# A decoder layer on one core: attended heads scaled on another engine, a bias carried by the matrix engine, and new order tables

## The chip, the cores and the metric

The kernel runs on one core of a Trainium2 chip. The core has a matrix engine (TensorE, PE in the profile; its weight loads are PEld), VectorE (DVE), ScalarE (ACT) and GpSimd (POOL); SyncE (SP) issues nearly all DMAs. Each engine works through its own queue in order; engines wait for each other by semaphores. PSUM is TensorE's output memory, eight banks of 128 x 512 fp32; GpSimd works on SBUF alone here. The metric is device time in microseconds (us), the median of several runs.

## The reference

For 64 sequences of 256 tokens of width 256, with a context of 120 tokens each:

```
x = x + selfattn(layernorm(x))         # 16 heads of 16, causal, ALiBi bias on the scores
x = x + crossattn(layernorm(x), ctx)   # 16 heads of 16, keys and values from ctx
x = x + tanh(layernorm(x) @ F0 @ F1 @ F2 + bias_ffn)
```

Projections have weights of 256 x 256 and a bias; softmax is exact, in fp32.

## The kernel before, in words

One sequence is worked in steps named by kind. The kernel is a software pipeline: in step t, work of the sequences t-2 to t+2 is mixed on all engines. The order of each engine's steps is written out in the table ORDER: an entry (kind, offset, part) means "this part of this kind, for sequence t + offset". `walk` unrolls the steps -2 to 5, loops over 6 to 61 two at a time (the context of two sequences is prepared together, so CTX_T, XK, XK_SAVE and LOAD_CTX come only in even steps), and unrolls the rest to 65.

The kinds of one sequence, in their order of data:

- LN1, LN2, LN3: layer norms. VectorE takes the moments (lines 969, 973), GpSimd makes the factors and normalises (lines 1125 to 1139). LN1_T, LN2_T, LN3_T: transposes on TensorE (line 530), then a split into a high part (ScalarE, line 772) and a rest (VectorE, line 925), as products are made in three fp32r matmuls per tile.
- Q, K, XQ, XK (line 546), V, OUT_PROJ, XOUT_PROJ, FFN (line 560), XV (line 571): projections. The feed-forward's three weights are multiplied ahead of the loop, so FFN is one projection. Twelve matmuls of 256 columns each (XV six).
- Q, K, XQ, XK are written in a high part and a rest to q_nat and k_nat, and SyncE stacks them into q_stack, k_stack, xq_stack, xk_stack by three DMAs each (Q_STACK, K_STACK, XQ_STACK, XK_STACK).
- MAX (12 banks, lines 599 and 605) and XMAX (8 banks, line 617): scores in bf16, whose negated row maxima VectorE reduces (lines 951, 959). MAX_T, XMAX_T: they are transposed (line 625), copied by ScalarE (line 826) and stacked by DMA (MAX_STACK, XMAX_STACK).
- SCORE (16, lines 633 and 634) and XSCORE (8, line 643): transposed scores, less the maxima; ScalarE takes exponentials into probs (lines 789, 798).
- ATTEND, XATTEND (two parts each, lines 657, 661, 675): probabilities times values, heads as rows. A column of ones beside the values gives the sums. On VectorE they have four parts: two turn the banks into `turned` (line 995), the third takes the reciprocal of the sums (line 1004) and multiplies (line 1006, into `normed`), the fourth turns back into `out_t` (line 1011).
- OUT_T, XOUT_T: high part of out_t by ScalarE (line 805), rest by GpSimd (line 1158). Then OUT_PROJ and XOUT_PROJ, and VectorE's residual adds (lines 1047, 1053). X_BIAS and RES_BIAS: GpSimd adds their biases to x_in and res (line 1150).
- FFN: VectorE adds the bias out of PSUM into chain_n (line 1059), ScalarE takes tanh in place (line 832), GpSimd adds it to res (line 1164), SyncE stores.

PSUM banks: three for maxima, two for scores, one for attends, two ("misc") for everything else, each ring taken in TensorE's order. Before a step takes a bank, it waits for the semaphore in GIVEN_BACK of the step that held it: `take_bank`. LN2_T takes the bank that V held, OUT_PROJ in odd steps that of FFN. The reciprocal is written into the attend bank that has been turned already, so that bank is given back by the multiply.

## Time and profile before

| | |
|---|---|
| median of 3 runs | 2281.48 us (2278.8 to 2284.31) |
| profiled execution: its own time, its span | 2281.68 us, 2280.0 us |
| granted TensorE clock over the span | 0.984 of 2.4 GHz, 1.00 in the loop |
| busy share: PE, DVE, ACT, POOL | 90%, 80%, 55%, 38% |
| DMA: share of the 16 engines, rate | 42%, 107 GB/s |

The profiled execution's own time is the time of that one execution; the span goes from its first to its last instruction. Busy time of an engine is not the same as being what ends last; for that the chain and the waits are read.

### The profile page before, as it was taken

The numbers are of one execution on the slowest core, as the hardware profiler recorded it, in microseconds if no ns is written. First come the engines' busy times: TensorE is split into PE (matmuls) and PEld (weight loads), VectorE is DVE, ScalarE is ACT, GpSimd is POOL, SyncE is SP. The second block draws the span as 40 slices with busy tenths as digits, with TensorE's granted clock in tenths as the row PEclk, the third lists the DMA queues.
The fourth block names the chain that finished last, engine by engine and source line by source line (L and its number), as shares of the span: only waits on it lengthen the run. The fifth ranks groups of instructions, "written<-read, shape, count | busy, mean of one in ns | idle before, by whom it ended". The sixth has DMA issues, their size and how long they took to land.

```text
span 2280.0 us, 63391 instructions
## 1 busy us (share of the span) xinstructions
PE 2047.2 (90%) x20552; PEld 1708.4 (75%) x20552; DVE 1819.7 (80%) x3584; ACT 1242.6 (55%) x2682; POOL 874.4 (38%) x1500
## 2 busy tenths in 40 slices
PE   3799999999999999999999999999999999999985
PEld 2577777777777777778777777777877777777773
DVE  4478888888888888888888888888888888888873
ACT  2255555555555555555555555555555555555551
POOL 3124334434433433443443343343344334334332
PEclk9799999999999999999999999999999999999997
DMA  7334344344344344434434434443443443444430
GB/s 138 89 104 113 105 115 115 103 115 113 102 116 109 103 115 109 113 102 113 123 102 116 104 102 116 114 109 104 118 115 103 112 113 102 116 107 110 105 90 24
DMA packets 165321, 244.81 MB, mean 107 GB/s; under 512 B 20128, under 2 KB 88464, under 8 KB 162200
## 3 DMA queue, kind: packets, MB, share of 16 engines
q1 hardware_dynamic: 163612, 244.21, 42.0%
q8 instruction: 27, 0.44, 0.1%
q10 hardware_dynamic: 1664, 0.01, 0.1%
q14 instruction: 18, 0.15, 0.0%
HBM read 53.13 MB, written 33.56 MB: 38 GB/s over the span
## 4 chain that ended last, share of the span: by engine, by line
PE 65%; POOL 10%; issue 9%; DVE 8%; ACT 4%; SPq 2%; DMA 2%; POOLq 1%; DVEq 0%; ACTq 0%
PE ps_misc L560 13%; PE ps_misc L546 12%; PE ps_attend L657 6%; PE ps_max L617 5%; PE ps_score L634 5%; PE ps_score L643 5%; PE ps_max L605 4%; PE ps_score L633 3%; POOL chain_t L1158 3%; PE ps_attend L675 3%; PE ps_attend L661 2%; DVE maxima_and_ident L951 2%; PE ps_misc L530 2%; POOL rstd_LN L1128 2%; PE ps_max L599 2%
## 5 line engine op out<-in xcount | busy, mean ns | idle before, releaser
L789 ACT ACTIVATE probs<-ps_score 128x384 f32<-128x384 f32 x1024 | 470.7, 493 | 279.3 <-PE ps_score L634 273.3
L951 DVE TENSOR_REDUCE maxima_and_ident<-ps_max 128x2 f32<-128x512 f32 (+1 forms) x768 | 480.6, 674 | 17.1 <-PE ps_max L605 13.0
L959 DVE TENSOR_REDUCE maxima_and_ident<-ps_max 128x4 f32<-128x480 f32 x512 | 316.0, 649 | 35.5 <-PE ps_max L617 32.9
L633 PE MATMUL ps_score<-q_stack,k_stack 128*128 128x128 f32 x1024 | 282.1, 276 | 66.8 <-ACT probs L789 59.4
L798 ACT ACTIVATE probs<-ps_score 120x512 f32<-120x512 f32 x512 | 293.4, 594 | 55.8 <-PE ps_score L643 43.9
L634 PE MATMUL ps_score<-q_stack,k_stack 128*128 128x256 f32 x1024 | 314.0, 335 | 0.0
L1164 POOL TENSOR_TENSOR res<-res,chain_n 128x512 f32<-128x512 f32 x64 | 82.0, 1281 | 580.9 <-ACT chain_n L832 580.9
L633 PEld LDWEIGHTS ps_score<-q_stack,k_stack 128*128 128x128 f32 x1024 | 195.5, 191 | 131.0 <-ACT probs L789 82.5
L643 PE MATMUL ps_score<-xq_stack,xk_stack 128*120 128x256 f32 x1024 | 231.7, 319 | 33.6 <-ACT probs L798 19.6
L1125 POOL TENSOR_SCALAR ve<-mv_LN 128x2 f32<-128x2 f32 x192 | 36.7, 191 | 538.3 <-DVE mv_LN L973 515.3
L1158 POOL TENSOR_TENSOR chain_t<-turned,chain_t 128x512 fp32r<-128x512 f32 x128 | 163.3, 1276 | 138.9 <-ACT chain_t L805 138.9
L643 PEld LDWEIGHTS ps_score<-xq_stack,xk_stack 128*120 128x120 f32 x1024 | 146.5, 185 | 85.5 <-ACT probs L798 55.7
L995 DVE STREAM_TRANSPOSE turned<-ps_attend 128x512 f32<-128x512 f32 x256 | 181.8, 710 | 27.5 <-PE ps_attend L661 17.5
L634 PEld LDWEIGHTS ps_score<-q_stack,k_stack 128*128 128x128 f32 x1024 | 196.3, 192 | 0.0
L605 PE MATMUL ps_max<-k_stack,q_stack 127*128 127x256 bf16 x1024 | 184.5, 281 | 7.0 <-DVE maxima_and_ident L951 7.0
L617 PE MATMUL ps_max<-xk_stack,xq_stack 127*128 127x120 bf16 x2048 | 167.7, 218 | 4.4 <-DMA xq_stack<-q_nat 2.7
L925 DVE TENSOR_TENSOR chain_t<-ps_misc,chain_t 128x512 fp32r<-128x512 f32 x128 | 88.5, 691 | 94.3 <-ACT chain_t L772 94.3
L657 PE MATMUL ps_attend<-probs,v_aug 128*32 128x256 f32 x2048 | 162.3, 384 | 1.1 <-ACT probs L789 1.1
L1139 POOL TENSOR_SCALAR chain_n<-res,rstd_LN,nmr_LN 128x256 f32<-128x256 f32 x256 | 140.3, 555 | 31.7 <-POOL nmr_LN L1134 31.7
L1128 POOL TENSOR_TENSOR rstd_LN<-ve,half 128x2 f32<-128x2 f32 x192 | 135.0, 703 | 16.0
L675 PE MATMUL ps_attend<-probs,xv_aug 120*32 120x256 f32 x2048 | 138.6, 388 | 1.0 <-ACT probs L798 1.0
L826 ACT ACTIVATE neg_rows<-ps_misc 32x128 fp32r<-32x128 f32 x128 | 34.3, 268 | 185.7 <-PE ps_misc L625 185.6
(148 smaller groups left out, 5131.1 us busy)
## 6 DMA issues: line engine op xcount, KB each, us to landing
k_stack<-k_nat SPq DMA_DIRECT2D x192, 256.0 KB, 3.8
q_stack<-q_nat SPq DMA_DIRECT2D x192, 256.0 KB, 5.0
xq_stack<-q_nat SPq DMA_DIRECT2D x192, 256.0 KB, 3.7
xk_stack<-scr_xk SPq DMA_DIRECT2D x192, 128.0 KB, 3.0
x_in<-in_x SPq DMA_DIRECT2D x64, 256.0 KB, 2.7
scr_xk<-k_nat SPq DMA_DIRECT2D x32, 512.0 KB, 2.9
out_y<-res SPq DMA_DIRECT2D x64, 256.0 KB, 2.2
ctx_in<-in_ctx SPq DMA_DIRECT2D x32, 240.0 KB, 3.3
```

Source lines behind the costliest of these rows:

```text
L546: mm = pe.matmul(bk[:, m, :], wt[w][:, k, m * P:(m + 1) * P], src_t(h, k), start=(k == 0 and n == 0), stop=(k == NB - 1 and n == 2))
L560: mm = pe.matmul(bk[:, m, :], src_t(h, k)[:, m * P:(m + 1) * P], wt[w][:, k, :], start=(k == 0 and n == 0), stop=(k == NB - 1 and n == 2))
L605: mm = pe.matmul(two[:, j, :], narrow(qs[0:SHIFT, h, P:T]), narrow(ks[0:SHIFT, h, :]), start=True, stop=True)
L617: mm = pe.matmul(bk[:, j * C:(j + 1) * C], narrow(xq_stack[0:SHIFT, h, qb * P:(qb + 1) * P]), narrow(xk_stack[0:SHIFT, b % 2, h, 0:C]), st ...
L633: pe.matmul(bk[:, P:T], ks[:, h, P:T], qs[:, h, P:T], start=True, stop=True)
L634: pe.matmul(bk[:, T:2 * T], ks[:, h, 0:P], qs[:, h, :], start=True, stop=True)\
L643: mm = pe.matmul(bk[0:C, j * T:(j + 1) * T], xk_stack[:, b % 2, h, 0:C], xq_stack[:, h, :], start=True, stop=True)
L657: pe.matmul(bk[32 * j:32 * j + 32, at:at + T], v_aug[b % 2][:, 0, h * VW:h * VW + 32], probs[:, h, P:3 * P], start=True, stop=False, skip_ ...
L789: act.activation(probs[:, h, :], bank_of("SCORE", i, b, h)[:, P:4 * P], ACT.Exp)\
L798: act.activation(probs[0:C, 2 * u:2 * u + 2, 0:T], blocks(bank_of("XSCORE", i, b, u))[0:C], ACT.Exp).then_inc(sem("xprobs_ready"), 1)
L951: dve.tensor_reduce(o, ins, AX.X, ALU.max, negate=True).then_inc(sem("max_taken"), 1)
L959: dve.tensor_reduce(neg_max["x"][:, 4 * g:4 * g + 4, qb], bk, AX.X, ALU.max, negate=True).then_inc(sem("xmax_taken"), 1)
```

## The change

It has three parts. First, the multiply of the attended heads by the reciprocals moves from VectorE to GpSimd. The reciprocals get a tile of their own in SBUF, `shares`, and the attend bank is given back by the second turn. VectorE's third part is the reciprocal alone, its fourth waits for GpSimd. Second, the feed-forward's bias goes into FFN's accumulation: two rows (a high part and a rest, at partitions 64 and 65, made ahead of the loop) times ones, one more matmul per half of the bank; tanh reads the bank itself, and the bank is given back by tanh. To make room, small tiles are put into one (`cols`). Third, the order tables of all engines are new. Cut:

```
@@ ORDER (step t; before -> after) @@
 "SP":  LOAD_X 2 at the end                  -> LOAD_X 1 at the head; LOAD_CTX behind XK_STACK
 "PE" after:
   LN2_T -1; XATTEND -2,1; SCORE 0,1; XQ -1; SCORE 2,3,4; LN1_T 1; SCORE 5,6; XOUT_PROJ -2; K 1; SCORE 7; Q 1;
   XMAX 0; SCORE 8,9; XMAX 1,2; CTX_T 0; XMAX 3; SCORE 10,11; ATTEND 0,0; SCORE 12; XMAX 4; SCORE 13; XMAX 5;
   SCORE 14; XMAX 6; SCORE 15; LN3_T -2; XMAX 7; ATTEND 0,1; XMAX_T -1; MAX 0,1; FFN -2; MAX 2,3,4; XSCORE 0; XK 0;
   MAX 5; XSCORE 1; XV 0; XSCORE 2; MAX 6,7,8; OUT_PROJ 0; XSCORE 3,4; MAX 9,10,11; XSCORE 5; XATTEND -1,0;
   XSCORE 6; V 1; MAX_T 1; XSCORE 7
 "PE" before, where it differs most:
   SCORE 2,3; LN1_T 1; SCORE 4,5; XOUT_PROJ -2; SCORE 6,7; K 1; SCORE 8; XMAX 0,1,2; SCORE 9,10; Q 1; ...
   ATTEND 0,1; XMAX_T -1; FFN -2; MAX 0,1,2; XK 0; XSCORE 0,1; ... MAX 7; OUT_PROJ 0; MAX 8,9; XSCORE 5; XV 0;
   XATTEND -1,0; XSCORE 6; MAX 10,11; V 1; MAX_T 1; XSCORE 7
 "ACT": XQ, XOUT_T, SCORE 2, 3, 4, LN1_T     -> XQ, SCORE 2, XOUT_T, SCORE 3, 4, LN1_T;
        SCORE 9, 10, Q                       -> SCORE 7, 8, 9, Q
 "DVE" after:
   XATTEND -2 part 0; LN2_T -1; XATTEND -2 parts 1,2,3; XQ -1; LN1_T 1; XOUT_PROJ -2; LN3 -2; K 1; XMAX 0..3; Q 1;
   CTX_T 0; ATTEND 0 part 0; XMAX 4..7; LN3_T -2; ATTEND 0 parts 1,2; MAX 0,1; ATTEND 0 part 3; MAX 2..5; XK 0;
   MAX 6,7,8; OUT_PROJ 0; LN2 0; MAX 9,10,11; LN1 2
 "DVE" before, where it differs:
   ATTEND 0 parts 1,2; FFN -2; ATTEND 0 part 3; MAX 0..4; XK 0; MAX 5,6,7; OUT_PROJ 0; MAX 8; LN2 0; MAX 9,10,11;
   XATTEND -1 part 0; LN1 2
 "POOL": RES_BIAS -2, LN3 -2, FFN -2, OUT_T 0, LN2 0, X_BIAS 1, LN1 2, XOUT_T -1
      -> OUT_T -1, RES_BIAS -2, LN2 -1, LN1 1, XATTEND -2, X_BIAS 1, XOUT_T -2, LN3 -2, ATTEND 0, FFN -2
```

```diff
-    "FFN": ("ffn_taken", 1), "XV": ("xv_taken", 1),
+    "FFN": ("tanh_done", 1), "XV": ("xv_taken", 1),
...
+        ffn_rows = sb("ffn_rows", [66, D], F32R)
+        ffn_ones = neg_rows[64:66, :].bitcast(F32R)
+        shares = sb("shares", [P, 32])
...
# tokens_out, on TensorE
+                        if kind == "FFN":
+                            mm = pe.matmul(bk[:, m, :], ffn_ones, ffn_rows[64:66, :], start=False, stop=True)
...
# tanh, on ScalarE
-                wait(act, "ffn_taken", 1, i, b, 1)
-                act.activation(chain_n[:, :, :], chain_n[:, :, :], ACT.Tanh).then_inc(sem("tanh_done"), 1)
+                wait(act, "FFN_pe", 1, i, b, 1)
+                act.activation(chain_n[:, :, :], blocks(bank_of("FFN", i, b)), ACT.Tanh)\
+                    .then_inc(sem("tanh_done"), 1)
...
# heads, on VectorE: parts 2 and 3
-                def norm(i, b):
-                    wait(dve, f"{name}_turned", 1, i, b, 1)
...
-                    share = bank_of(kind, i, b, 1)[:, 0:32].unsqueeze(2)
-                    dve.reciprocal(share, pairs[:, :, HD:HD + 1]).then_inc(sem(f"{name}_rsum"), 1)
-                    wait(dve, f"{name}_rsum", 1, i, b, 1)
-                    dve.tensor_tensor(scaled, pairs[:, :, 0:HD], share.to_broadcast([P, 32, HD]), ALU.mult)\
                         .then_inc(sem(taken), 1)
+                def share(i, b):
+                    wait(dve, taken, 2, i, b, 2)
+                    dve.reciprocal(shares[:, :].unsqueeze(2), pairs[:, :, HD:HD + 1])\
+                        .then_inc(sem(f"{name}_shares"), 1)
+
                 def turn_back(i, b):
-                    wait(dve, taken, 2, i, b, 2)
+                    wait(dve, f"{name}_scaled", 1, i, b, 1)
...
-            def ffn_bias(i, b, _):
-                wait(dve, "FFN_pe", 1, i, b, 1)
-                bk = blocks(bank_of("FFN", i, b))
-                dve.tensor_tensor(chain_n[:, :, :], bk,
-                                  bo["ffn"][:, :].unsqueeze(1).to_broadcast([P, NB, D]), ALU.add)\
-                    .then_inc(sem("ffn_taken"), 1)
...
# on GpSimd
+            def scale(name):
+                pairs = turned[:, :, :, :, :].rearrange("p u c e w -> p (u c e) w")
+                scaled = normed[:, :, :, :, :].rearrange("p u c e w -> p (u c e) w")
+
+                def f(i, b, _):
+                    wait(pool, f"{name}_shares", 1, i, b, 1)
...
+                    pool.tensor_tensor(scaled, pairs[:, :, 0:HD],
+                                       shares[:, :].unsqueeze(2).to_broadcast([P, 32, HD]), ALU.mult)\
+                        .then_inc(sem(f"{name}_scaled"), 1)
+                return f
+                "ATTEND": scale("OUT_T"), "XATTEND": scale("XOUT_T"),
```

The two rows are made ahead of the loop by one small DMA, one ScalarE copy and three small VectorE instructions.

## Rows read from the trace of the kernel before

**Rows 1.** Busy time in one loop period: engine, busy us, instructions; clock, DMA.

```profile
1003.23:1070.38 67.15, 62.41 (x642) 52.30 (x641) 56.10 (x112) 38.41 (x84) 26.80 (x46) 1.00 0.42 110
```

**Rows 2.** The chain that ended last, one period: start us, us, what.

```profile
1004.95 0.25 PE ps_attend L661 x8
...
1011.70 1.43 PE ps_misc L560 x12
...
1025.69 1.70 PE ps_misc L560 x12
...
1038.46 0.22 PE ps_attend L661 x8
...
1053.20 0.63 PE ps_misc L530 x4
...
1059.79 1.70 PE ps_misc L560 x12
```

**Rows 3.** Timeline of TensorE: start us, us, line, operation [idle before it <- releaser].

```profile
1011.45 0.37 PE L560 MATMUL ps_misc<-w_o_hi,chain_t 128*128 128x256 f32 x1
...
1016.24 0.37 PE L560 MATMUL ps_misc<-w_v_hi,self_t 128*128 128x256 f32 x1
...
1018.86 0.66 PE L530 MATMUL ps_misc<-maxima_and_ident,chain_n 128*128 128x128 f32 x4 [0.60 <-ACT v_aug L811]
...
1022.64 0.22 PE L633 MATMUL ps_score<-q_stack,k_stack 128*128 128x128 f32 x1
...
1023.11 0.60 PE L530 MATMUL ps_misc<-maxima_and_ident,self_n 128*128 128x128 f32 x4
1024.71 0.33 PE L633 MATMUL ps_score<-q_stack,k_stack 128*128 128x128 f32 x1 [1.00 <-ACT probs L789]
```

**Rows 4.** Timeline of VectorE.

```profile
1005.98 0.36 DVE L1004 RECIPROCAL ps_attend<-turned 128x32 f32<-128x32 f32 x1
...
1007.58 0.70 DVE L1011 STREAM_TRANSPOSE turned<-normed 128x512 f32<-128x512 f32 x1
1008.20 4.83 DVE L951 TENSOR_REDUCE maxima_and_ident<-ps_max 128x4 f32<-128x512 f32 x8
...
1020.79 0.70 DVE L995 STREAM_TRANSPOSE turned<-ps_attend 128x512 f32<-128x512 f32 x1
...
1022.65 0.71 DVE L1011 STREAM_TRANSPOSE turned<-normed 128x512 f32<-128x512 f32 x1
```

**Rows 5.** Timeline of ScalarE.

```profile
1023.65 0.63 ACT L805 ACTIVATE chain_t<-turned 128x512 fp32r<-128x512 f32 x1
```

**Rows 6.** Timeline of GpSimd.

```profile
1009.64 1.28 POOL L1158 TENSOR_TENSOR chain_t<-turned,chain_t 128x512 fp32r<-128x512 f32 x1
...
1024.36 1.27 POOL L1158 TENSOR_TENSOR chain_t<-turned,chain_t 128x512 fp32r<-128x512 f32 x1 [1.38 <-ACT chain_t L805]
```

**Rows 7.** Groups by shape: busy us, mean ns | idle before, releasers.

```profile
L1158 POOL TENSOR_TENSOR chain_t<-turned,chain_t 128x512 fp32r<-128x512 f32 x128 | 163.3, 1276 | 138.9 <-ACT chain_t L805 138.9
...
L560 PE MATMUL ps_misc<-w_ffn_hi,chain_t 128*128 128x256 f32 x512 | 109.2, 296 | 2.2 <-DVE chain_t L925 2.2
...
L1006 DVE TENSOR_TENSOR normed<-turned,ps_attend 128x512 f32<-128x512 f32 x128 | 87.9, 686 | 4.4
...
L1059 DVE TENSOR_TENSOR chain_n<-ps_misc,bias_ffn 128x512 f32<-128x512 f32 x64 | 43.7, 682 | 6.1 <-PE ps_misc L560 6.1
```

**Rows 8.** Timeline of VectorE, ahead of the loop.

```profile
31.06 6.72 DVE L894 TENSOR_SCALAR bias_q<-bias_q 128x2 f32<-128x2 f32 x1 [6.81 <-DMA bias_xv<-in_b_xv]
```

**Rows 9.** Timeline of GpSimd, ahead of the loop.

```profile
34.25 3.51 POOL L1115 MEMSET xk_stack<- 128x4096 f32 x1
```

**Rows 10.** Timeline of VectorE, Q's rest.

```profile
1033.17 0.88 DVE L934 SCALAR_TENSOR_TENSOR q_nat<-ps_misc,bias_q,q_nat 128x256 fp32r<-128x256 f32 x2
```

**Rows 11.** The page, DMA issues: count, KB each, us to landing.

```profile
q_stack<-q_nat SPq DMA_DIRECT2D x192, 256.0 KB, 5.0
...
x_in<-in_x SPq DMA_DIRECT2D x64, 256.0 KB, 2.7
```

110 lines of the change are left out of this document (65 added, 45 removed).

## The prediction

> **What bounds the kernel now.** I read the page first, for the span: 2280.0 us, in a profiled execution of 2281.68 us, which is 0.2 us above the median of the runs shown (2281.48) and is what the sum is made against. Then busy time by stretch: the loop repeats every two sequences (the context is prepared for pairs), and one such period, 67.15 us, holds 62.41 us of TensorE, 56.10 of VectorE, 38.41 of ScalarE and 26.80 of GpSimd [rows 1]. Busy TensorE is not TensorE at its peak: twelve projection matmuls that follow each other take 1.43 us, 0.12 each, though each is booked at 0.30 [rows 2, 7]. So the next view was the chain that ended last. It lies on TensorE for most of the period and leaves it at a few places; I cut a step there in three, by three starts on TensorE [rows 2, 3].
>
> A is the end of the second self-attend (its last piece starts at 1004.95 and lasts 0.25: 1005.20). Stretch 1 goes from A to LN2_T, stretch 2 from LN2_T to the cross output projection XOUT_PROJ, stretch 3 from there to the next A. In the step without XK they are 1018.86 - 1005.20 = 13.66, 1025.69 - 1018.86 = 6.83 and 1038.68 - 1025.69 = 12.99 us, together 33.48. In the step with XK: 1053.20 - 1038.68 = 14.52, 1059.79 - 1053.20 = 6.59, and what is left of 67.15: 12.56 [rows 1, 2, 3].
>
> What ends last in each: at the end of stretch 1 LN2_T waits 0.60 us for ScalarE's copy of V's bank [rows 3]; V came late, because the maxima and the output projection before it waited for VectorE. In the timeline of VectorE the reader is to see that it works without a gap from the second turn of the heads through eight maxima, 0.60 us apart [rows 4]. In stretch 2 TensorE waits for exponentials (1.00 us at 1024.71) and then for the heads: turn, reciprocal, scaling, turn back, ScalarE's copy, GpSimd's rest, projection [rows 3, 4, 5, 6]. In stretch 3 TensorE has hardly a gap.
>
> **Part 1: scaling on GpSimd.** Two VectorE multiplies of 0.686 us a step go, and two GpSimd tensor_tensors of the same 128x512 elements come [rows 7]. No row has this shape (32 runs of 16 elements against one repeated number), so I bound it: from below VectorE's own 0.69, from above twice GpSimd's two-input row of 1.276, so 2.55. I take 1.28, as that row is the same engine, element count and operand number; 0.08 us for each hand-over, which is what separates ScalarE's copy from GpSimd's rest (1023.65 + 0.63 = 1024.28, and 1024.36) [rows 5, 6].
>
> Reciprocal to turn back then takes 0.36 + 0.08 + 1.28 + 0.08 = 1.80 us. It was 1007.58 - 1005.98 = 1.60 in the self heads, where the feed-forward's add stood between, and 1.12 to 1.13 in the cross heads (the reciprocal starts 0.74 after 1020.79, the turn back at 1022.65) [rows 4].
>
> **Part 2: the bias on TensorE.** The VectorE add (0.682 us) goes, and tanh reads the bank itself. Two matmuls of 256 columns come: 0.12 us each at the pace of the projection, 0.24 in all; the upper bound is 0.30 each with nothing overlapped, 0.60 [rows 7]. I take 0.24, as the neighbours are of the same width.
>
> **Stretch 1, in the new order.** The turn ends where it did. VectorE: reciprocal at 1005.98 (0.36 long), MAX 0 and MAX 1 from about 1006.37, 0.60 each, free at 1007.58; the turn back waits for GpSimd until 1005.98 + 1.80 = 1007.78. The third maximum starts at about 1008.40, where before the first one started (1008.20): VectorE is two maxima ahead, 1.2 us, less 0.2 [rows 4]. What hides the scaling is those two maxima; without them the turn back would cost 1.2 us more. ScalarE copies the heads at about 1008.5; tanh has ended by then, and GpSimd's add of it ends at about 1009.56, so the rest runs from 1009.56, against 1009.64 before [rows 6]: a tie. OUT_PROJ, which now follows MAX 8 and not MAX 7, waits for that maximum's bank: it starts at about 1011.15, 0.3 before 1011.45. From OUT_PROJ to V it was 1016.24 - 1011.45 = 4.79 us. XV (six matmuls, 0.71) and one maximum leave that piece and two cross scores enter it; a maximum or a score is 512 columns, 0.24 at the projections' pace: 4.79 - 0.71 + 0.24 = 4.32. V starts at 1015.47, 0.77 sooner [rows 3]. LN2_T keeps its 2.62 us behind V. With XK in the stretch the same walk gives 0.7 less. Mean: -0.75 us a step. The normalisation's moments (LN2, then the next LN1) come to VectorE no later than before, and the next input, whose load waits for the residual and takes 2.7 us [rows 11], lands as LN1 is due, 3 us after it.
>
> **Stretch 2.** From LN2_T: second cross turn at 1.93 as before, reciprocal 2.68, turn back 2.68 + 1.80 = 4.48 (before 3.79), ending at 5.19. ScalarE had the heads' copy behind XQ's two halves at 4.79; now it stands behind one exponential more and starts at 5.23, ends 5.86; GpSimd's rest 5.94 to 7.22, XOUT_PROJ at 7.28 [rows 4, 5, 6]. Of the scaling's 0.69 us, part was hidden by ScalarE: +0.45 against 6.83, +0.69 against 6.59, mean +0.57. GpSimd is free in time: its LN1 ends 0.2 us before the reciprocal, and the bias add behind the scaling ends before the copy. XQ's rest on VectorE is queued behind the turn back, 0.5 us later; the stack it feeds is read only 6 us after.
>
> **At nothing.** FFN's bank is now held until tanh has read it, not until the add; its next user, XV or OUT_PROJ, comes 3 us later at the least. The attend bank is free a reciprocal and a multiply sooner, and its next fill is 9 us off. SyncE's LOAD_X moves from the end of one step to the head of the next, which is the same place behind XK_SAVE; XK_STACK, LOAD_CTX and MAX_STACK queue behind it, and the transposed maxima that MAX_STACK takes come some 4 us after the residual that LOAD_X waits for.
>
> **Stretch 3.** It holds one score less (SCORE 6 now precedes XOUT_PROJ): -0.24 us, as two take 1023.11 - 1022.64 = 0.47 [rows 3].
>
> Sum: -0.75 + 0.57 - 0.24 = -0.42 us a step. From 150 to 2150 us are some 60 full steps: -25 us. Three small VectorE instructions and a copy are added ahead of the loop, some +1. So 2281.7 - 24 = 2258 us.
>
> A rule that speaks against part 1 has a row. A VectorE tensor_scalar of 128x2 took 6.72 us and ended at 37.78; GpSimd's third memset ended at 34.25 + 3.51 = 37.76 [rows 8, 9]. The Trainium skill (SBUF — State Buffer, section "SBUF: two separate sides") calls the pair of ports that both engines share an exclusive lock, held for a whole instruction; the trace agrees for that shape. The reciprocal, which wrote to PSUM, now reads and writes SBUF. Should it be held as that one was, it would wait for the last half of LN1's normalisation (0.55 us; a whole 128x512 add there takes 1.28).
>
> **The rivals.**
> (a) Slower: the scaling is dear. Stretch 2 carries each further microsecond in full, as only 0.2 us is hidden there. At 1.28 + 24/60 = 1.68 us the gain is gone; at 2.55 the time is 2258 + 60 x 1.27 = 2334; half way, 2296. For it: the odd shape. Against: the two-input row holds 1.276 on the same engine.
> (b) No change: MAX 0 now precedes FFN, so it wants q_stack 1.43 us sooner. Q's rest ended at 1034.05, 4.6 us ahead of A [rows 10]; Q's stacking takes 5.0 us to land at the median [rows 11], which FFN covered before. A wait of 0.4 us in each step behind A, passed on through FFN and tanh to OUT_PROJ, gives 2258 + 24 = 2282. Against: Q's matmuls move up, and MAX 4 behind it waits for VectorE anyway.
> (c) No change: the lock on the reciprocal, 0.28 us at the mean of a wait up to 0.555: 2258 + 17 = 2275, at worst 2291.
> (d) More gain: stretch 2 does not grow, since the exponentials are better placed and hide the scaling, or because the scaling costs 0.7: -0.99 us x 60 = -59, 2223.
>
> **Chances.** Forecast 0.48 (its own range 2242 to 2274, a third of a step's sum either way being unsure), (d) 0.14, (b) 0.10, (c) 0.05, (a) 0.23. A change of 0.2%, 4.6 us, is about what a measurement of this kernel tells from none: faster 0.62, same 0.15, slower 0.23. The range must reach from (d) to past the middle of (a): 2220 to 2303.
>
> **What would show it.** Right: scaling of 1.2 to 1.4 us on GpSimd in the lines; stretch 1 shorter by 0.6 to 0.9, stretch 2 longer by 0.4 to 0.7, stretch 3 shorter by 0.1 to 0.4; VectorE busy 2 us less a step. Wrong: scaling over 1.68 us, a wait of the maxima on q_stack's transfer, a reciprocal over 0.5 us, or the two bias matmuls at over 0.3 us each in the pace of the line.

## The result, and the profile after

| | before | after |
|---|---|---|
| median (runs) | 2280.57 us (4) | 2324.47 us (4; 2323.53 to 2330.7) |
| profiled execution, span | 2281.68, 2280.0 us | 2330.7, 2329.0 us |
| busy: PE, DVE, ACT, POOL | 2047, 1820, 1243, 874 us | 2101, 1721, 1220, 1010 us |

The ratio is 1.0194, 95% interval 1.0179 to 1.0208: slower by 1.9%. The forecast was 2258 us, in a range of 2220 to 2303. The change does what it says, and VectorE has 99 us less to do, yet the loop is longer. One period of it, from A to the second A behind it (length, busy time of PE, PEld, DVE, ACT, POOL with counts, granted clock, DMA; it answers to [rows 1]):

```profile
1029.37:1097.48 68.11, 63.84 (x645) 53.53 (x645) 52.93 (x105) 37.68 (x83) 31.04 (x50) 1.00 0.42 109
```

Two steps take 68.11 us in place of 67.15, with VectorE at 52.93 in place of 56.10.

The groups by shape first: the moved multiply on GpSimd, the new bias matmuls with their weight loads, and the reciprocal (they answer to [rows 7] and to the reciprocal of [rows 4]).

```profile
L1185 POOL TENSOR_TENSOR normed<-turned,shares 128x512 f32<-128x512 f32 x128 | 135.6, 1059 | 498.1 <-DVE shares L1028 495.9
L575 PE MATMUL ps_misc<-ffn_rows,neg_rows 2*128 2x256 f32 x128 | 49.4, 386 | 0.0
L1028 DVE RECIPROCAL shares<-turned 128x32 f32<-128x32 f32 x128 | 45.3, 354 | 4.4
L575 PEld LDWEIGHTS ps_misc<-ffn_rows,neg_rows 2*128 2x128 f32 x128 | 23.6, 185 | 17.5 <-issue 0.9
```

The multiply takes 1.06 us, cheaper than the 1.28 of the forecast, and the reciprocal 0.354, against 0.362 before: neither is what went wrong. What the bias matmuls cost isn't in their mean of 386 ns, since a busy TensorE is booked with overlap; it is in the starts. TensorE of the changed kernel, in the step without XK (start, us, line, operation; as [rows 3]):

```profile
1030.19 0.40 PE L612 MATMUL ps_max<-k_stack,q_stack 127*128 127x128 bf16 x4 [0.56 <-DMA q_stack<-q_nat]
...
1030.57 0.37 PE L571 MATMUL ps_misc<-w_ffn_hi,chain_t 128*128 128x256 f32 x1
...
1031.25 0.28 PE L571 MATMUL ps_misc<-w_ffn_hi,chain_t 128*128 128x256 f32 x1
1031.46 0.38 PE L575 MATMUL ps_misc<-ffn_rows,neg_rows 2*128 2x256 f32 x1
1031.77 0.39 PE L571 MATMUL ps_misc<-w_ffn_hi,chain_t 128*128 128x256 f32 x1
...
1032.68 0.38 PE L575 MATMUL ps_misc<-ffn_rows,neg_rows 2*128 2x256 f32 x1
1032.99 0.40 PE L618 MATMUL ps_max<-k_stack,q_stack 127*128 127x256 bf16 x2
...
1036.35 0.39 PE L571 MATMUL ps_misc<-w_o_hi,chain_t 128*128 128x256 f32 x1
...
1043.33 0.65 PE L538 MATMUL ps_misc<-maxima_and_ident,chain_n 128*128 128x128 f32 x4 [0.67 <-ACT v_aug L826]
...
1050.61 0.39 PE L571 MATMUL ps_misc<-w_xo_hi,chain_t 128*128 128x256 f32 x1
```

Two things are to be seen. MAX 0 waits 0.56 us for the stacked Q. And the line of matmuls, 0.12 us apart elsewhere, breaks at each bias matmul: 0.21 from its neighbour to it, 0.31 from it to the next. The feed-forward takes 1032.99 - 1030.57 = 2.42 us, and MAX 2, which stands behind it, comes late. The same stretch on VectorE, ScalarE and GpSimd (as [rows 4, 5, 6]):

```profile
1030.18 0.35 DVE L1028 RECIPROCAL shares<-turned 128x32 f32<-128x32 f32 x1
1030.63 1.29 DVE L979 TENSOR_REDUCE maxima_and_ident<-ps_max 128x4 f32<-128x512 f32 x2
1031.83 0.70 DVE L1033 STREAM_TRANSPOSE turned<-normed 128x512 f32<-128x512 f32 x1
1033.43 0.69 DVE L979 TENSOR_REDUCE maxima_and_ident<-ps_max 128x2 f32<-128x512 f32 x1 [0.90 <-PE ps_max L618]
```

```profile
1033.10 0.60 ACT L847 ACTIVATE chain_n<-ps_misc 128x512 f32<-128x512 f32 x1 [3.08 <-PE ps_misc L575]
1033.59 0.62 ACT L820 ACTIVATE chain_t<-turned 128x512 fp32r<-128x512 f32 x1
```

```profile
1030.62 1.06 POOL L1185 TENSOR_TENSOR normed<-turned,shares 128x512 f32<-128x512 f32 x1 [6.88 <-DVE shares L1028]
1033.77 1.28 POOL L1192 TENSOR_TENSOR res<-res,chain_n 128x512 f32<-128x512 f32 x1 [2.10 <-ACT chain_n L847]
1035.00 1.29 POOL L1173 TENSOR_TENSOR chain_t<-turned,chain_t 128x512 fp32r<-128x512 f32 x1
```

A, the end of the second self-attend, is at 1029.37 here. Up to the turn back all is as the forecast walked it: the two maxima at A + 1.26 (forecast 1.17), the turn back at 2.46 (2.58). The third maximum was due at 3.20 and starts at 4.06, after 0.90 us of waiting for MAX 2. Tanh, too, waits for the feed-forward; the heads' copy stands behind it, and the rest on GpSimd behind tanh's add: 5.63 where the forecast had 4.36. OUT_PROJ starts at 6.98, 0.06 behind the end of that rest; the forecast had 5.95, the kernel before 6.25. LN2_T comes at 13.96; the walk of this step had 12.89, the kernel before 13.66. That this isn't one step's accident shows in VectorE's largest group over the whole span (the idle time before it, and its releasers, stand at the end). First the kernel before, then the changed one:

```profile
L951 DVE TENSOR_REDUCE maxima_and_ident<-ps_max 128x2 f32<-128x512 f32 (+1 forms) x768 | 480.6, 674 | 17.1 <-PE ps_max L605 13.0 <-PE ps_max L599 3.9
```

```profile
L979 DVE TENSOR_REDUCE maxima_and_ident<-ps_max 128x2 f32<-128x512 f32 (+1 forms) x768 | 481.3, 679 | 69.9 <-PE ps_max L618 59.7 <-PE ps_max L612 3.5
```

VectorE's maxima waited 13.0 us in all for those matmuls before, and wait 59.7 now: (59.7 - 13.0)/64 = 0.73 us a step more.

The steps by stretch, medians over 23 steps of each kind, all taken from the starts on TensorE. Here stretches 1 and 3 are cut at the first matmul of the second self-attend, some 1.5 us ahead of A; their differences are not touched by that.

| us | without XK: 1, 2, 3 | with XK: 1, 2, 3 |
|---|---|---|
| before | 15.21, 6.83, 11.48 | 16.01, 6.59, 11.02 |
| after | 15.48, 7.54, 11.30 | 16.19, 6.97, 10.91 |
| difference | +0.27, +0.71, -0.18 | +0.18, +0.38, -0.11 |

Mean of the differences: stretch 1 +0.23, stretch 2 +0.55, stretch 3 -0.15, together +0.63 us a step. The forecast was -0.75, +0.57, -0.24.

### The profile page after: what moved, and what is told of

Same layout as the page of the kernel before. It is cut to its first block, busy times and chain, and to the rows that moved or that the text cites. A ratio compares the mean times of both kernels' runs of the same rounds, so it can differ in the third digit from the quotient of the medians.

```text
span 2329.0 us, 63506 instructions
## 1 busy us (share of the span) xinstructions
PE 2101.3 (90%) x20680; PEld 1754.5 (75%) x20680; DVE 1720.5 (74%) x3396; ACT 1220.3 (52%) x2683; POOL 1009.6 (43%) x1628
## 4 chain that ended last, share of the span: by engine, by line
PE 67%; DMA 11%; DVE 6%; issue 5%; ACT 5%; POOL 4%; SPq 2%; ACTq 0%; DVEq 0%; POOLq 0%
PE ps_misc L571 17%; PE ps_misc L554 14%; DMA q_stack<-q_nat 7%; PE ps_max L618 5%; PE ps_score L656 4%; PE ps_attend L688 4%; PE ps_score L647 4%; POOL chain_t L1173 4%; PE ps_max L630 3%; DMA q_stack<-neg_rows 3%; PE ps_score L646 3%; PE ps_max L612 3%; PE ps_attend L670 3%; PE ps_misc L584 2%; PE ps_misc L575 2%
## 5 line engine op out<-in xcount | busy, mean ns | idle before, releaser
L979 DVE TENSOR_REDUCE maxima_and_ident<-ps_max 128x2 f32<-128x512 f32 (+1 forms) x768 | 481.3, 679 | 69.9 <-PE ps_max L618 59.7
L646 PE MATMUL ps_score<-q_stack,k_stack 128*128 128x128 f32 x1024 | 293.2, 286 | 68.4 <-ACT probs L804 56.5
L1185 POOL TENSOR_TENSOR normed<-turned,shares 128x512 f32<-128x512 f32 x128 | 135.6, 1059 | 498.1 <-DVE shares L1028 495.9
L647 PE MATMUL ps_score<-q_stack,k_stack 128*128 128x256 f32 x1024 | 320.1, 337 | 0.0
L1140 POOL TENSOR_SCALAR cols<-cols 128x2 f32<-128x2 f32 x192 | 36.8, 192 | 495.8 <-DVE cols L1001 473.7
L656 PE MATMUL ps_score<-xq_stack,xk_stack 128*120 128x256 f32 x1024 | 222.9, 311 | 1.2 <-ACT probs L813 0.9
L630 PE MATMUL ps_max<-xk_stack,xq_stack 127*128 127x120 bf16 x2048 | 184.8, 220 | 2.2 <-DMA xq_stack<-q_nat 2.0
L1154 POOL TENSOR_SCALAR chain_n<-res,cols 128x256 f32<-128x256 f32 x256 | 140.3, 555 | 31.8 <-POOL cols L1149 31.8
L1033 DVE STREAM_TRANSPOSE turned<-normed 128x512 f32<-128x512 f32 x128 | 90.7, 709 | 77.8 <-POOL normed L1185 76.6
L795 ACT ACTIVATE k_nat<-ps_misc,bias_k 128x256 fp32r<-128x256 f32 x128 | 53.7, 471 | 179.9 <-PE ps_misc L554 179.9
L1143 POOL TENSOR_TENSOR cols<-cols 128x2 f32<-128x2 f32 x192 | 134.0, 698 | 16.0
```

What stands on the lines that cost most here:

```text
L630: mm = pe.matmul(bk[:, j * C:(j + 1) * C], narrow(xq_stack[0:SHIFT, h, qb * P:(qb + 1) * P]), narrow(xk_stack[0:SHIFT, b % 2, h, 0:C]), st ...
L646: pe.matmul(bk[:, P:T], ks[:, h, P:T], qs[:, h, P:T], start=True, stop=True)
L647: pe.matmul(bk[:, T:2 * T], ks[:, h, 0:P], qs[:, h, :], start=True, stop=True)\
L656: mm = pe.matmul(bk[0:C, j * T:(j + 1) * T], xk_stack[:, b % 2, h, 0:C], xq_stack[:, h, :], start=True, stop=True)
L979: dve.tensor_reduce(o, ins, AX.X, ALU.max, negate=True).then_inc(sem("max_taken"), 1)
```

## The experiments

The kernel before, timed beside them, had a median of 2279 to 2280 us throughout. The edits are cut, and of the order tables only lines that change are shown, against the kernel that the text names. Falls of the granted clock inside the loop are counted from the profiled execution; the kernel before has none, the changed one two.

### The bias matmul

**No bias matmul**, in the changed kernel; its output lacks the feed-forward's bias.

```diff
-                        if kind == "FFN":
-                            mm = pe.matmul(bk[:, m, :], ffn_ones, ffn_rows[64:66, :], start=False, stop=True)
```

> The changed kernel without its two bias matmuls in the feed-forward (the bias is left out of the output). Theory B (the two-row matmuls cost about 0.46 us each, 0.93 a step, on the path of the first stretch): 0.6 to 0.9 us a step less, some 62 steps, 2270 to 2287 us. Theory W (the maxima stand ahead of the feed-forward's projection and wait for the stacked Q): only 0.24 us a step less, 2308 to 2314. Theory S (the scaling on GpSimd): the same, 2308 to 2314.

Measured: 2301.84 us, ratio 1.0088 (1.0059 to 1.0116). Stretch 1 is 14.67 and 15.40 us, 0.81 and 0.79 less than after, for two matmuls that were forecast at 0.24. But the time is 23 us less and not 49, so that it lies in none of the ranges: this kernel has 22 falls of the clock in its loop (below).

**The bias over all 128 rows**, the same result: 126 more rows of zeros, and a column of ones as weights.

```diff
-        ffn_rows = sb("ffn_rows", [66, D], F32R)
+        ffn_rows = sb("ffn_rows", [P, D], F32R)
...
-                            mm = pe.matmul(bk[:, m, :], ffn_ones, ffn_rows[64:66, :], start=False, stop=True)
+                            mm = pe.matmul(bk[:, m, :], ffn_ones[:, :].to_broadcast([P, P]), ffn_rows[:, :],
+                                           start=False, stop=True)
```

> The changed kernel with the bias matmul over all 128 rows: a column of ones repeated as weights, and the bias tile filled with zeros outside its two rows. The result is the same. If the dear part is that the operands lie in two rows only, each bias matmul falls to the pace of its neighbours, 0.12 us, so 0.69 us a step less: 2280 to 2290. If any thirteenth matmul with other weights costs this much, no change: 2320 to 2328. Theories W and S without B: 2320 to 2328.

Measured: 2296.2 us, 1.0073 (1.0049 to 1.0098), 14 falls. Stretch 1 is 14.90 and 15.52 us: 0.62 less than after at the mean, with the same matmuls of 64 times as many rows. The time stays 6 us above the first expectation, and the kernel is not faster than before.

**The bias alone**: the orders of before, the multiply on VectorE, and two rows.

```diff
 "DVE":
-        ("FFN", -2, 0), ("ATTEND", 0, 3), ("MAX", 1, 0), ("MAX", 1, 1), ("MAX", 1, 2),
+        ("ATTEND", 0, 3), ("MAX", 1, 0), ("MAX", 1, 1), ("MAX", 1, 2),
```

> The orders of the kernel before and the multiply on VectorE, with only the feed-forward's bias as two rows on TensorE and tanh read from PSUM. The feed-forward on TensorE grows by about 0.9 us a step, and VectorE loses an add of 0.68 us a step between the reciprocal and the turn back. If the matmuls lie on the path: 2295 to 2335 us. If VectorE's saving pays for them: 2270 to 2290 us. Theory R expects no drop of the clock in the loop.

Measured: 2305.53 us, 1.0116 (1.0089 to 1.0143), no fall. So with the two rows the kernel is some 27 us slower even without the new orders, although VectorE's add is gone. (As in the changed kernel, the reciprocals stand in `shares` and the attend bank is given back by the second turn, here and in the kernels made from it.) TensorE's weight loads show why (start, us). Here, with two rows:

```profile
1150.11 0.19 PEld L571 LDWEIGHTS ps_misc<-w_ffn_hi,chain_t 128*128 128x128 f32 x1
1150.43 0.18 PEld L575 LDWEIGHTS ps_misc<-ffn_rows,neg_rows 2*128 2x128 f32 x1
1150.73 0.19 PEld L571 LDWEIGHTS ps_misc<-w_ffn_hi,chain_t 128*128 128x128 f32 x1
1150.84 0.19 PEld L571 LDWEIGHTS ps_misc<-w_ffn_lo,chain_t 128*128 128x128 f32 x1
```

And in the next kernel but one, which has all rows and is otherwise the same:

```profile
1137.32 0.19 PEld L571 LDWEIGHTS ps_misc<-w_ffn_hi,chain_t 128*128 128x128 f32 x1
1137.44 0.19 PEld L575 LDWEIGHTS ps_misc<-ffn_rows,ffn_ones 128*128 128x128 f32 x1
1137.55 0.19 PEld L571 LDWEIGHTS ps_misc<-w_ffn_hi,chain_t 128*128 128x128 f32 x1
```

Loads of 128 rows follow each other in 0.12 us, under the matmuls. The load of two rows starts 0.32 us behind the one before it, and the next load of 128 rows 0.30 us behind that: neither lies under the matmul ahead of it as the others do. The Trainium skill (TensorEngine Tiling (Array Packing), section "Key Properties") says that changing between tiling modes drains TensorE. The trace agrees, with those 0.32 and 0.30 us, if two rows count as another mode than 128. That they do is inferred, and no run separates the number of the rows from their place, partitions 64 and 65.

**Two rows, side by side.** If the price is that of the change between kinds, one pair of neighbours pays it once less.

```diff
                     for m in range(NB):
+                        if kind == "FFN" and m == 1:
+                            pe.matmul(bk[:, m, :], ffn_ones, ffn_rows[64:66, :], start=True, stop=False)
...
-                        if kind == "FFN":
+                        if kind == "FFN" and m == 0:
                             mm = pe.matmul(bk[:, m, :], ffn_ones, ffn_rows[64:66, :], start=False, stop=True)
```

> The kernel of e6_bias_alone_old_orders (2305.5 us) with the two bias matmuls side by side: the second starts its block's sum in place of ending it, same result. If the dear thing is each change between operands of 2 rows and of 128: the feed-forward on TensorE 1.8 to 2.1 us in place of 2.36 and 2275 to 2292 us. If each two-row matmul has its own price: 2.3 us and 2300 to 2310 us.

Measured: 2284.63 us, 1.0024 (1.0013 to 1.0036), 21 us less than with two rows apart, from the order of the same matmuls. TensorE:

```profile
1140.53 0.28 PE L573 MATMUL ps_misc<-w_ffn_hi,chain_t 128*128 128x256 f32 x1
1140.74 0.38 PE L577 MATMUL ps_misc<-ffn_rows,neg_rows 2*128 2x256 f32 x1
1140.96 0.28 PE L570 MATMUL ps_misc<-ffn_rows,neg_rows 2*128 2x256 f32 x1
1141.16 0.39 PE L573 MATMUL ps_misc<-w_ffn_hi,chain_t 128*128 128x256 f32 x1
```

0.21 into the pair, 0.22 within, 0.20 out of it: the feed-forward takes 2.13 us (1139.86 to 1141.99), between 2.41 apart and 1.74 with all rows. The weight loads (start, us) show where the pair stops:

```profile
1140.41 0.19 PEld L573 LDWEIGHTS ps_misc<-w_ffn_hi,chain_t 128*128 128x128 f32 x1
1140.74 0.18 PEld L577 LDWEIGHTS ps_misc<-ffn_rows,neg_rows 2*128 2x128 f32 x1
1140.84 0.18 PEld L570 LDWEIGHTS ps_misc<-ffn_rows,neg_rows 2*128 2x128 f32 x1
1141.16 0.19 PEld L573 LDWEIGHTS ps_misc<-w_ffn_hi,chain_t 128*128 128x128 f32 x1
```

The second load of two rows follows the first by 0.10 us; 0.33 and 0.32 lie ahead of the pair and behind it. So the price, 2.13 - 1.74 = 0.39 us for the pair and (2.41 - 1.74)/2 = 0.34 for each alone, is that of the change from one kind to the other and back.

**The bias alone, over all rows**, in the orders of before.

```diff
-                            mm = pe.matmul(bk[:, m, :], ffn_ones, ffn_rows[64:66, :], start=False, stop=True)
+                            mm = pe.matmul(bk[:, m, :], ffn_ones[:, :].to_broadcast([P, P]), ffn_rows[:, :],
+                                           start=False, stop=True)
```

> The orders of the kernel before, the multiply on VectorE, and the feed-forward's bias on TensorE over all 128 rows (the same result). With two rows it took 2305.5 us. If the two-row operands are what is dear (about 0.7 us a step beside operands of 128 rows): 2255 to 2275 us, faster than the kernel before, whose VectorE still adds the bias. If VectorE's time in this stretch decides: 2290 to 2310 us.

Measured: 2274.35 us, 0.9975 (0.9964 to 0.9986), no fall. This beats both kernels: 31 us from two rows against all, and taking the add from VectorE is a gain after all, though a small one (with the reciprocals in `shares`, which no run separates from it). Stretch 1 is 0.38 shorter than before without XK and 0.25 longer with it.

**The same, and XSCORE 0 ahead of XK**, to take away the wait of VectorE in the step with XK.

```diff
 "PE":
-        ("XK", 0, 0), ("XSCORE", -1, 0), ("XSCORE", -1, 1), ("MAX", 1, 3), ("MAX", 1, 4),
+        ("XSCORE", -1, 0), ("XK", 0, 0), ("MAX", 1, 3), ("XSCORE", -1, 1), ("MAX", 1, 4),
 "ACT":
-        ("OUT_T", 0, 0), ("XK", 0, 0), ("XSCORE", -1, 0),
+        ("OUT_T", 0, 0), ("XSCORE", -1, 0), ("XK", 0, 0),
```

> The kernel of e11_bias_alone_all_rows (2274 us) with XSCORE 0 ahead of XK and MAX 3 ahead of XSCORE 1 on TensorE, and XSCORE 0 ahead of XK on ScalarE. In the step with XK VectorE waited 0.41 us for MAX 3 there. If that wait is passed on: 2258 to 2268 us. If it only meets the next wait: 2270 to 2280 us.

Measured: 2279.11 us, 0.9999 (0.9989 to 1.0008). The step with XK got longer still, 34.04 against 33.87 us, and the wait did not go: VectorE waits 0.78 us for MAX 3 there, where it was 0.41. XSCORE 0, which now comes first, waits for the transfer of xq_stack in all 7 steps of 240 us, where it did in 4.

### The multiply on GpSimd

**The multiply back on VectorE**, all else as changed.

```diff
+                    dve.tensor_tensor(scaled, pairs[:, :, 0:HD], shares[:, :].unsqueeze(2).to_broadcast([P, 32, HD]),
+                                      ALU.mult).then_inc(sem(f"{name}_scaled"), 1)
...
-                "ATTEND": scale("OUT_T"), "XATTEND": scale("XOUT_T"),
```

> The changed kernel with the scaling back on VectorE (with its reciprocals in SBUF), all else as changed. Theory S: the second stretch gets its 0.42 us a step back, 2295 to 2302, or more. Theory B: TensorE is late in the first stretch whoever scales; there VectorE has 0.5 to 0.9 us of idle time a step to take its multiply, so the second stretch alone gains: 2298 to 2312. If VectorE is again what ends last in the first stretch: 2324 or more.

Measured: 2365.31 us, 1.0369 (1.0352 to 1.0386), 13 falls: 41 us worse than on GpSimd. That is not the price of the old place alone, as the next kernel shows.

**Only the cross-attended heads back on VectorE**, in the kernel with all rows.

```diff
+                    if name == "XOUT_T":
+                        wait(dve, f"{name}_shares", 1, i, b, 1)
...
+                        dve.tensor_tensor(scaled, pairs[:, :, 0:HD],
+                                          shares[:, :].unsqueeze(2).to_broadcast([P, 32, HD]), ALU.mult)\
+                            .then_inc(sem(f"{name}_scaled"), 1)
...
-                "ATTEND": scale("OUT_T"), "XATTEND": scale("XOUT_T"),
+                "ATTEND": scale("OUT_T"),
```

> The kernel of e2_bias_all_rows (2296 us) with the multiply of the cross-attended heads back on VectorE (the self-attended ones stay on GpSimd; orders as they are). If the hand-over to GpSimd makes stretch 2 longer (forecast: 0.57 us) and with it the drops of the clock: 2250 to 2275 us, few drops. If the new order of stretch 2 makes it longer, whoever multiplies: 2290 us or more and drops as before.

Measured: 2313.6 us, 1.0141 (1.0122 to 1.0159), 13 falls, stretch 2 at 7.70 and 7.57 us, longer than with the hand-over (7.50 and 6.97). The number is within the second expectation, but the reason is neither of the two. VectorE's and GpSimd's timelines, and the multiply's durations (ns: min/median/max):

```profile
1045.83 0.35 DVE L1032 RECIPROCAL shares<-turned 128x32 f32<-128x32 f32 x1
1046.22 1.75 DVE L1038 TENSOR_TENSOR normed<-turned,shares 128x512 f32<-128x512 f32 x1
```

```profile
1046.13 1.29 POOL L1176 TENSOR_TENSOR x_in<-x_in,bias_o 128x512 f32<-128x512 f32 x1
```

```profile
L1038 DVE TENSOR_TENSOR normed<-turned,shares x64: 691/1725/1836, 149.9 to 2299.1; 128x512 f32<-128x512 f32 x64
```

The multiply that took 0.686 in the kernel before [rows 7] takes 1.73: it begins at 1046.22 while GpSimd adds x_in's bias, until 1047.42, and ends 0.55 us behind it. Its second operand was in PSUM before, where 61 of the 128 multiplies ran beside GpSimd and all took 686 to 689 ns; it is in SBUF now. In the first kernel of this pair the 61 multiplies that ran beside GpSimd have a median of 1727 ns, and the 67 others took 691 to 695. The Trainium skill (SBUF — State Buffer, section "SBUF: two separate sides") has a VectorE instruction with two SBUF inputs and a GpSimd one that reads SBUF shut each other out for a whole instruction. The trace agrees with the rule, to 0.14 us: a multiply that began only behind the add would end 0.69 behind it. The reciprocal, with one input, never was held: 352 to 356 ns in all 128 of the changed kernel, 61 of them beside GpSimd. So this lock weighs on both kernels of this pair (in the first the multiply takes 1.18 us at the mean), and neither gives the gain of the move by itself; what stretch 2 would be with the multiply on VectorE in the new order stays open.

**The multiply alone on GpSimd, orders of before.** The bias is VectorE's again.

```diff
 "POOL":
-        ("RES_BIAS", -2, 0), ("LN3", -2, 0), ("FFN", -2, 0), ("OUT_T", 0, 0), ("LN2", 0, 0),
-        ("X_BIAS", 1, 0), ("LN1", 2, 0), ("XOUT_T", -1, 0),
+        ("RES_BIAS", -2, 0), ("LN3", -2, 0), ("ATTEND", 0, 0), ("FFN", -2, 0), ("OUT_T", 0, 0), ("LN2", 0, 0),
+        ("X_BIAS", 1, 0), ("LN1", 2, 0), ("XATTEND", -1, 0), ("XOUT_T", -1, 0),
```

> The orders and the feed-forward bias of the kernel before, and only the multiply by the reciprocals moved to GpSimd (on GpSimd's list behind LN3 for the self-attention and ahead of XOUT_T for the cross-attention). Theory R (the new orders cause the clock drops in the loop, and the two-row matmuls cause most of the rest): no drop to the half level in the loop, and a time of 2262 to 2283 us, since VectorE's 1.28 us multiply is replaced by 1.06 us on GpSimd, partly covered by the feed-forward's add on VectorE. Theory G (more work on GpSimd itself makes the waits that let the clock fall): drops in the loop and 2285 us or more.

Measured: 2418.48 us, 1.062 (1.0601 to 1.0638), 43 falls. **Both parts in the orders of before**, all rows, with the same list on GpSimd:

> Both parts of the change in the orders of the kernel before, the bias matmul over all 128 rows (same result). Theory R: no clock drops in the loop, so it lies below the same kernel in the new orders (2296 us): 2260 to 2285 us. If the old orders are what is bad for the changed kernel: above 2300 us.

Measured: 2414.99 us, 1.0605 (1.0585 to 1.0624), 45 falls. Theory R fell: the old orders are far worse for the moved multiply, as it was placed here. By the price of a fall found below, 1.49 us, the 43 falls are some 64 of the 139 us. GpSimd in the first of the two:

```profile
1005.88 1.09 POOL L1136 TENSOR_SCALAR self_n<-x_in,cols 128x256 f32<-128x256 f32 x2 [0.24 <-POOL cols L1131]
1006.93 1.06 POOL L1167 TENSOR_TENSOR normed<-turned,shares 128x512 f32<-128x512 f32 x1
1009.48 1.28 POOL L1155 TENSOR_TENSOR chain_t<-turned,chain_t 128x512 fp32r<-128x512 f32 x1 [1.49 <-ACT chain_t L808]
```

The reciprocal had ended at 1005.87, and the multiply stands behind LN1 until 1006.93; VectorE's turn back waits 2.15 us. An engine that was 38% busy was not free when the multiply was due; a place ahead of LN1 was not tried.

**The multiply alone, new orders**, the bias added on VectorE behind the turn back.

```diff
-        ("MAX", 1, 0), ("MAX", 1, 1), ("ATTEND", 0, 3), ("MAX", 1, 2), ("MAX", 1, 3), ("MAX", 1, 4),
+        ("MAX", 1, 0), ("MAX", 1, 1), ("ATTEND", 0, 3), ("FFN", -2, 0), ("MAX", 1, 2), ("MAX", 1, 3), ("MAX", 1, 4),
```

> The new orders with only the multiply on GpSimd; the bias is added on VectorE as before (between the turn back and the maxima of group 2), with no bias matmul. Against the kernel without any bias (2302 us) VectorE has 0.68 us a step more: 2295 to 2330 us, with drops of the clock in the loop, if the new orders cause them (theory R); 2265 to 2285 us and no drop, if the matmuls or the missing add cause them.

Measured: 2314.52 us, 1.0155 (1.0138 to 1.0172), 8 falls. Without any bias on TensorE the change is still slower than before.

### Stretch 1 and the order

**The feed-forward ahead of MAX 0 and 1**, and the turn back ahead of them on VectorE.

```diff
-        ("XMAX_T", -1, 0), ("MAX", 1, 0), ("MAX", 1, 1), ("FFN", -2, 0), ("MAX", 1, 2),
+        ("XMAX_T", -1, 0), ("FFN", -2, 0), ("MAX", 1, 0), ("MAX", 1, 1), ("MAX", 1, 2),
...
-        ("MAX", 1, 0), ("MAX", 1, 1), ("ATTEND", 0, 3), ("MAX", 1, 2), ("MAX", 1, 3), ("MAX", 1, 4),
+        ("ATTEND", 0, 3), ("MAX", 1, 0), ("MAX", 1, 1), ("MAX", 1, 2), ("MAX", 1, 3), ("MAX", 1, 4),
```

> The changed kernel with FFN ahead of MAX 0 and MAX 1 again on TensorE, and so the turn back of the self heads ahead of MAX 0 and 1 on VectorE. Theory W: the wait for the stacked Q (0.55 us in every second step) goes and tanh comes 0.5 us sooner: 2295 to 2310. Theory B: the bias matmuls cost what they did, and VectorE now stands idle while GpSimd scales: 2322 to 2345.

Measured: 2356.89 us, 1.0328 (1.0307 to 1.0348), 11 falls, above both expectations. The two maxima do hide the multiply, as the forecast had it: without them VectorE's turn back waits 1.18 us for GpSimd in each step (forecast 1.2). Of that stretch 1 shows 0.31 us a step (MAX 0's wait on Q goes with the same edit); the rest of the 32 us is nine more falls, some 13 us.

**Q copied earlier**, in the kernel with all rows.

```diff
 "ACT":
-        ("SCORE", 1, 7), ("SCORE", 1, 8), ("SCORE", 1, 9), ("Q", 2, 0),
+        ("SCORE", 1, 7), ("Q", 2, 0), ("SCORE", 1, 8), ("SCORE", 1, 9),
 "DVE":
-        ("XMAX", -1, 0), ("XMAX", -1, 1), ("XMAX", -1, 2), ("XMAX", -1, 3), ("Q", 1, 0),
+        ("XMAX", -1, 0), ("XMAX", -1, 1), ("Q", 1, 0), ("XMAX", -1, 2), ("XMAX", -1, 3),
```

> The kernel of e2_bias_all_rows (2296 us) with the copy of Q on ScalarE moved up by two exponentials and its rest on VectorE by two maxima, so that the stacked Q lands about 1 us sooner. Theory Q (the wait of MAX 0 on the stacked Q, 0.5 us in every second step, lies on the path): no such wait and 2274 to 2286 us. If the maxima behind it wait for VectorE anyway: 2290 to 2303 us.

Measured: 2297.48 us, 1.0078 (1.0061 to 1.0094), 12 falls; no gain. The wait of MAX 0 was halved, from 0.5 to 0.3 us in every second step. Stretch 1 without XK is shorter by 0.31 (14.59), but stretch 3 with XK longer by 0.28 (11.20): given back.

**Stretch 1 of the change alone**: the kernel of 2274 us, the self-attended heads on GpSimd, two maxima ahead of the feed-forward.

```diff
 "PE":
-        ("FFN", -2, 0), ("MAX", 1, 0), ("MAX", 1, 1), ("MAX", 1, 2),
+        ("MAX", 1, 0), ("MAX", 1, 1), ("FFN", -2, 0), ("MAX", 1, 2),
 "DVE":
-        ("ATTEND", 0, 3), ("MAX", 1, 0), ("MAX", 1, 1), ("MAX", 1, 2),
+        ("MAX", 1, 0), ("MAX", 1, 1), ("ATTEND", 0, 3), ("MAX", 1, 2),
 "POOL":
-        ("RES_BIAS", -2, 0), ("LN3", -2, 0), ("FFN", -2, 0), ("OUT_T", 0, 0), ("LN2", 0, 0),
+        ("RES_BIAS", -2, 0), ("LN3", -2, 0), ("ATTEND", 0, 0), ("FFN", -2, 0), ("OUT_T", 0, 0), ("LN2", 0, 0),
```

> The kernel of e11_bias_alone_all_rows (2274 us) with only stretch 1 of the change added: the self-attended heads scaled on GpSimd, MAX 0 and MAX 1 ahead of the feed-forward on TensorE and ahead of the turn back on VectorE; the cross-attended heads stay on VectorE and the rest of the order as before. If the forecast's walk of stretch 1 holds (VectorE another 0.7 us ahead): 2244 to 2260 us. Theory Q: MAX 0 waits 0.4 us or more in each step for the stacked Q and eats it: 2266 to 2285 us. If scaling on GpSimd brings nothing in stretch 1: above 2285 us.

Measured: 2355.77 us, 1.0342 (1.0325 to 1.0359), no fall. The time is that of the third case, but the trace has theory Q's wait, three times as long as theory Q put it. TensorE's waits over 240 us (us in all, times, longest):

```profile
PE ps_max L613 <- DMA q_stack<-q_nat: 8.9, 7, 1.5
```

MAX 0 waits 8.9/7 = 1.27 us in each step. **The same, with Q earlier:**

```diff
 "PE":
-        ("K", 1, 0), ("SCORE", 0, 8), ("XMAX", -1, 0), ("XMAX", -1, 1), ("XMAX", -1, 2),
+        ("K", 1, 0), ("SCORE", 0, 8), ("Q", 1, 0), ("XMAX", -1, 0), ("XMAX", -1, 1), ("XMAX", -1, 2),
 "ACT":
-        ("K", 1, 0), ("SCORE", 0, 9), ("SCORE", 0, 10), ("Q", 1, 0),
+        ("K", 1, 0), ("Q", 1, 0), ("SCORE", 0, 9), ("SCORE", 0, 10),
 "DVE":
-        ("XMAX", -1, 0), ("XMAX", -1, 1), ("K", 1, 0), ("XMAX", -1, 2), ("XMAX", -1, 3), ("Q", 1, 0),
+        ("K", 1, 0), ("XMAX", -1, 0), ("XMAX", -1, 1), ("Q", 1, 0), ("XMAX", -1, 2), ("XMAX", -1, 3),
```

> The kernel of e14_self_scale_alone with Q earlier (its matmuls ahead of the first cross maxima, its copy right behind K's, its rest behind the second cross maximum). Theory Q: no wait of MAX 0 on the stacked Q, 10 to 25 us less than e14. If that wait lies beside the wait for VectorE: the same time as e14 within 6 us.

Measured: 2357.73 us, 1.034 (1.0323 to 1.0357). The wait on Q falls to 3.9/7 = 0.56 us a step, and stretch 1 by 0.7, but stretch 3, through which Q was moved, grows by 0.7 (11.46 to 12.21). So this stretch can't be had alone: its first maximum needs a Q that the other stretch delivers.

**The rest ahead of tanh's add on GpSimd**, in the kernel with all rows.

```diff
-        ("OUT_T", -1, 0), ("RES_BIAS", -2, 0), ("LN2", -1, 0), ("LN1", 1, 0), ("XATTEND", -2, 0),
-        ("X_BIAS", 1, 0), ("XOUT_T", -2, 0), ("LN3", -2, 0), ("ATTEND", 0, 0), ("FFN", -2, 0),
+        ("RES_BIAS", -2, 0), ("LN2", -1, 0), ("LN1", 1, 0), ("XATTEND", -2, 0),
+        ("X_BIAS", 1, 0), ("XOUT_T", -2, 0), ("LN3", -2, 0), ("ATTEND", 0, 0), ("OUT_T", 0, 0), ("FFN", -2, 0),
```

> The kernel of e2_bias_all_rows (2296 us) with GpSimd's rest of the attended heads ahead of its add of tanh; in the trace of e2 the rest starts 0.49 us later behind the end of the attention than the forecast has it, because that add, of 1.29 us, stands in front. Theory T (this queue on GpSimd is the missing 0.35 us of stretch 1): 2270 to 2285 us. If OUT_PROJ waits for TensorE's own order, or for VectorE: 2290 to 2302 us.

Measured: 2334.08 us, 1.0244 (1.0198 to 1.0291), 9 falls. Without XK OUT_PROJ comes 0.24 us sooner behind A (6.16 against 6.40), with XK no sooner (7.03 against 7.04). Even so theory T fell: a new wait came, for the store that follows tanh's add and frees the tile of the next residual (VectorE's waits, 240 us):

```profile
DVE res L1072 <- DMA out_y<-res: 6.1, 7, 1.5
```

### The clock

In the kernel without a bias matmul, stretch 3 without XK has a median of 12.78 us, against 11.29 with all rows. The windows of that kernel (length, busy time of PE, PEld, DVE, ACT, POOL with counts, granted clock, DMA) show XOUT_PROJ and K in one such step, and the time behind them:

```profile
1039.40:1042.60 3.20, 3.20 (x17) 3.20 (x16) 0.95 (x3) 0.08 (x1) 0.00 (x0) 0.50 0.56 127
1043.00:1046.00 3.00, 3.00 (x32) 2.92 (x31) 1.81 (x6) 1.49 (x4) 1.66 (x5) 1.00 0.06 13
```

17 matmuls in 3.20 us at 0.50, which is 1.2 GHz, and 32 in 3.00 us at 2.4: one fall costs 12.78 - 11.29 = 1.49 us. Within the kernel with all rows it is the same: stretch 3 without XK takes 12.79 us in the 10 steps that have a fall there and 11.29 in the 19 that have none. Ahead of the fall shown TensorE had waited 0.68 us at LN2_T and 0.93 at SCORE 4. The 22 falls of the kernel without a bias matmul are 33 us, the 14 in the profiled execution of the one with all rows 21; that execution took 2308.47 us, 12 more than the median. By the medians of its stretches, which hold no fall, that one has steps of 33.69 and 33.42 us, where the kernel before has 33.52 and 33.62: level in the loop. Over the loop, from 150 to 2200 us, TensorE is busy 1904 us in the kernel before, which has no fall, and 1911 with all rows.

**A filler ahead of LN2_T**, in the kernel with all rows: six matmuls whose result is overwritten.

```diff
+                    if kind == "LN2_T":
+                        for n in range(6):
+                            pe.matmul(bk[:, 0, :], w_hi["xq"][:, n % 2, 0:P], w_hi["xq"][:, 1 - n % 2, :],
+                                      start=True, stop=True)
+                        wait(pe, ready, 1, i, b, 1)
```

> The kernel of e2_bias_all_rows (changed kernel, bias matmul over all 128 rows, 2296 us, with drops of TensorE's clock in the loop) with six matmuls of 256 columns (about 0.65 us at full pace) added on TensorE ahead of LN2_T, where it waits 0.7 us for the normalised rows; their result is overwritten. Theory I (TensorE's waiting around LN2_T and SCORE 4 is what lets the clock fall, and the falls cost about 1.7 us each): no or few drops in the loop, and 2265 to 2285 us in spite of the added work. Theory N (the drops have another cause, or cost nothing): drops as before and 2296 to 2335 us.

Measured: 2312.71 us, 1.0148 (1.0131 to 1.0165), 4 falls instead of 14; over all its runs the mean granted clock is 0.978 to 0.984, against 0.967 to 0.977. That speaks for a part of the waiting there in the falls, as theory I says. But the filler isn't free: stretch 1 grows by 0.73 in both kinds of step, and stretch 2 gives back 0.52 of it without XK, so that 0.45 a step or 27 us remain, more than the falls gave back.

**LN1_T back ahead of SCORE 4**, to fill the other wait with real work.

```diff
-        ("SCORE", 0, 2), ("SCORE", 0, 3), ("SCORE", 0, 4), ("LN1_T", 1, 0), ("SCORE", 0, 5),
+        ("SCORE", 0, 2), ("SCORE", 0, 3), ("LN1_T", 1, 0), ("SCORE", 0, 4), ("SCORE", 0, 5),
```

> The kernel of e2_bias_all_rows with one entry moved: LN1_T between SCORE 3 and SCORE 4 on TensorE, as in the kernel before, so that 0.45 us of work fills the wait ahead of SCORE 4. Theory I: fewer drops of the clock and 2270 to 2290 us. Theory N: no difference, 2290 to 2303 us.

Measured: 2314.0 us, 1.0139 (1.0115 to 1.0163), 22 falls: theory I missed here. All kernels with the new order of stretch 2 have falls, and of those with the old order only the two whose multiply stood behind LN1; which wait it is within that stretch stays open.

## Why the prediction was wrong, point by point

- **Scaling**: right in its direction, 1.06 us in place of 1.28. Rival (a), a dear multiply, did not come, and neither did (c): the reciprocal was not held.
- **Stretch 2**: forecast +0.57, measured +0.55, and that agreement is luck. The walk had +0.45 without XK and +0.69 with it; measured are +0.71 and +0.38. The turn back comes 0.3 us sooner than the walk had it (4.21 and 4.17 us behind LN2_T, against 4.48), as the multiply is cheaper. With XK ScalarE's copy follows at once, at 4.92, and XOUT_PROJ at 6.97. Without XK the copy stands behind ScalarE's other work until 5.50 (5.23 in the walk), and XOUT_PROJ comes at 7.54. In the step shown above it comes at 7.28, as the walk had it, but that step is among the shortest of its kind. Rival (d), no growth, did not come.
- **Stretch 3**: forecast -0.24, measured -0.15.
- **Stretch 1 is the step that failed**: forecast -0.75, measured +0.23, a miss of 0.98 us a step, some 59 us over 60 steps of the 66 between 2258 and 2324.
  - The term that was mis-sized most is "the bias on TensorE", 0.24 us, with an upper bound of 0.60; and the sum carries it at nothing, as the walk of this stretch goes by VectorE. It came to 0.89: the feed-forward takes 1.53 us without a bias matmul, 1.75 with all rows (as forecast), 2.42 with two. Both bounds priced the two matmuls by the width of what streams through, at their own row's pace; the price lay in the change to an operand of two rows and back, and half of it in the *next* matmul's load. That the two rows are the cause is shown (31 us in one order of the work, 28 in the other, for the same sum). Of the 0.67 between two rows and all, stretch 1 took 0.62, since MAX 2 and tanh stand behind the feed-forward: 37 us.
  - The other 0.36 us stays with all rows, and is read from that kernel's trace; no run tests it alone. The walk had OUT_PROJ 0.3 us sooner than before. It starts at 6.40 us behind A without XK and 7.04 with it (6.29 and 6.99 before), although the third maximum on VectorE is not late (3.38 and 2.98, forecast 3.20). With XK TensorE's longest wait between A and OUT_PROJ is 0.11 us at the median, and what stands there fills the time at the pace of the projections: 1.75 for the feed-forward, 1.43 for XK, 0.71 for XV and 12 x 0.24 for nine maxima and three scores are 6.77 us (an estimate), and MAX 0 to OUT_PROJ takes 6.67. So TensorE's own queue holds: XV and MAX 8, whose going the walk counted behind OUT_PROJ (4.32 us from there to V; measured 4.38 and 4.34), now stand ahead of it, and the walk did not add them there. Without XK, OUT_PROJ starts 0.06 us behind the end of GpSimd's rest: the tie with tanh's add was lost by some 0.5 us, but taking the add away brought a worse wait.
  - Rival (b) was there in part: MAX 0 waits for Q 0.56 us in the steps without XK, which makes the feed-forward and tanh late. The forecast gave it 0.4 us in each step and a chance of 0.10; its counter-argument, that Q's matmuls move up, holds for only half of the steps. Moving Q shortens stretch 1 by 0.15 at the mean but gives it back in stretch 3.
- **What no rival had**: that TensorE's clock falls in the loop. In the profiled execution of the changed kernel its two falls cost about 3 us; in the two kernels that mend the feed-forward in the new orders they take 33 and 21 us.
- VectorE is relieved by 1.55 us a step (99 us over 64), where 2 was forecast. The time it gained went into waiting: 77 us in all for GpSimd's multiply, which the forecast had in its walk, and 47 us more for MAX 2, which it had not.

Two of the signs that the prediction named for being wrong came: the maxima's wait on q_stack's transfer, and bias matmuls of over 0.3 us each in the pace of the line (0.89 for two). So more than half of the miss, 37 of 66 us, lies where the change had added two small matmuls to TensorE, the engine that bounds the kernel. With that mended the changed loop is level with the loop before but for the falls of the clock, and not faster; with the bias added on VectorE again the change still is 35 us slower. Of its parts only the bias, over all rows and in the old orders, is faster: 2274 us.

## What to carry to other kernels

An instruction added to the engine that bounds a kernel is priced by the spacing of its neighbours only if its operands have their shape; else look for a row of the change between shapes, both into it and out of it, and where there is none, let the upper bound hold a full stop on both sides. Filling an operand with zeros to the full 128 rows was worth 31 us here in one order of the work and 28 in the other. A step moved out of one piece of a queue stands in another: it is added there, on the engine's own line, even where another engine seems to end last. And a mean that agrees is looked at by its parts, as two misses of opposite sign gave the +0.55 of stretch 2. An engine's free time is free only at the places in its queue where the moved work is due: the same multiply on GpSimd, alone, made the kernel 139 us slower in one order table and 35 us in another, falls of the clock included.

## What the runs showed of the hardware

- A matmul with operands of two rows between matmuls of 128 rows isn't overlapped on either side: 0.21 + 0.31 us of spacing, against 0.12 + 0.12; the second of two such neighbours loads its weights 0.10 us behind the first.
- A VectorE multiply of 128x512 fp32 with both inputs in SBUF took 0.69 us at the least and 1.73 at the median where a GpSimd add that reads SBUF ran beside it; with one of the inputs in PSUM all 128 took 0.69, 61 of them beside GpSimd.
- GpSimd multiplies 128x512 by 32 repeated values in 1.06 us; a full second operand of that size takes it 1.28.
- The granted clock fell to 1.2 GHz in a loop in which TensorE was busy 1911 us of 2050, and held 2.4 GHz in one with 1904; a fall costs 1.49 us.
